# Routed expert tiles: row buffers freed once turned, a third accumulator, the expert number read earlier

**Profiler page.** The page is one execution under the profiler, slowest core; times in us unless marked ns, Lnnn a source line. Parts: engine busy times, 40 slices in busy tenths (PEclk is TensorE's granted clock), DMA queues, the critical chain, the costliest instruction groups (busy, mean ns, idle before and its releaser), DMA issues. The chain is left out here.

```text
span 4186.1 us, 45675 instructions
## 1 busy us (share of the span) xinstructions
PE 2655.5 (63%) x13636; PEld 2026.4 (48%) x13636; DVE 1939.6 (46%) x4885; ACT 956.3 (23%) x2074; POOL 964.8 (23%) x824
## 2 busy tenths in 40 slices
PE   0368888874499964499991333307886265587784
PEld 0346666762255543388881222206675243455552
DVE  8366666658566634001112777722222542344443
ACT  0112222213156620122220111102221010233331
POOL 0011111110000022300004000031112477566663
PEclk9975555557699975799996666658998577899997
DMA  6010000002534201445444000065544634576776
GB/s 237 8 33 0 0 0 0 0 11 53 79 52 59 36 7 58 157 160 192 164 164 146 8 8 0 8 224 187 189 167 176 246 130 149 111 119 113 114 120 152
DMA packets 248253, 401.69 MB, mean 96 GB/s; under 512 B 73388, under 2 KB 197240, under 8 KB 234280
## 3 DMA queue, kind: packets, MB, share of 16 engines
q1 hardware_dynamic: 195880, 310.33, 24.1%
q0 software_dynamic: 52224, 89.56, 10.3%
HBM read 256.54 MB, written 142.96 MB: 95 GB/s over the span
## 5 line engine op out<-in xcount | busy, mean ns | idle before, releaser
L1886 POOL DMA_INDIRECT scr_acc<-me_y,me_x x224 | 348.9, 1558 | 217.6 <-DMA scr_acc<-me_y,me_x 138.4
L1792 PE MATMUL banks<-me_w_all,me_xT 128*128 x896 | 252.7, 405 | 76.5 <-ACT me_xT L1825 57.1
L1053 DVE TENSOR_REDUCE ah_max<-banks 128x1 f32<-128x640 f32 (+4 forms) x224 | 208.1, 954 | 118.2 <-PE banks L942 117.8
L2169 PE MATMUL banks<-eg_xT,eg_w 128*128 128x256 f32 x1024 | 233.5, 387 | 6.8 <-DVE eg_xT L2202 3.5
L2181 PE MATMUL banks<-eg_w,eg_hT 128*128 128x256 f32 x1024 | 225.6, 379 | 0.0
L1034 ACT ACTIVATE ah_probs<-banks 128x512 f32<-128x512 f32 x336 | 191.5, 596 | 130.5 <-PE banks L973 79.8
L2043 POOL DMA_INDIRECT l_tc_y<-scr_y_slots,l_pos x96 | 93.2, 971 | 545.3 <-PEq L2032 516.7
L1792 PEld LDWEIGHTS banks<-me_w_all,me_xT 128*128 128x128 f32 x896 | 153.1, 190 | 134.7 <-issue 121.2
L2169 PEld LDWEIGHTS banks<-eg_xT,eg_w 128*128 128x128 f32 x1024 | 198.7, 195 | 37.0 <-issue 9.1
L1860 DVE SCALAR_TENSOR_TENSOR me_hid<-banks,me_w,me_silu 128x128 f32<-128x128 f32 x224 | 78.6, 351 | 295.6 <-ACT me_silu L1835 295.6
L1646 POOL DMA_INDIRECT scr_rows<-me_rows,rg_pos x192 | 184.8, 963 | 106.9 <-issue 61.8
(11 more groups left out here) (527 smaller groups left out, 5596.3 us busy)
## 6 DMA issues: line engine op xcount, KB each, us to landing
ec_w<-in_m_w SPq DMA_DIRECT2D x36, 1282.0 KB, 6.2
eg_w<-in_m_w SPq DMA_DIRECT2D x36, 1028.0 KB, 5.0
eg_w<-in_m_w SPq DMA_DIRECT2D x36, 1024.0 KB, 7.0
me_x<-scr_rows SPq DMA_DIRECT2D x224, 146.0 KB, 2.4
scr_slots<-ssm_zeros SPq DMA_DIRECT2D x5, 4096.0 KB
ec_x<-scr_slots SPq DMA_DIRECT2D x40, 512.0 KB, 6.6
me_w_all<-in_m_w SPq DMA_DIRECT2D x4, 3072.0 KB, 23.9
eg_x<-scr_slots SPq DMA_DIRECT2D x40, 256.0 KB, 6.9
```

What stands on the lines that cost most here:

```text
L1053: dve.tensor_reduce(mx[:, G % 2, qc, heads[0]:heads[0] + k], src, AX_X, ALU.max).then_inc(pair_free[n % 2], 1)
L1792: mm = pe.matmul(ps[:, 2 + i % 2, 0:2 * P], xT[:, i % 3, d], w, start=(d == 0), stop=(d == DC - 1))
L1886: pool.indirect_dma_start(g.scr_acc[i % NACC], at, y[:, i % YRING], None, compute_op=ALU.add).then_inc(added[i % NACC], 16)
L2169: mm = pe.matmul(ps[:, k % 4, 0:TS], wA[:, i % AHEAD, d * F + f * P:d * F + (f + 1) * P], xT[:, i % 2, d, :], start=(d == 0), stop=(d == D ...
```

**Starting point.**

| What | us |
|---|---|
| median of 3 runs (4187.86 to 4193.23) | 4190.34 |
| the profiled execution | 4188.09 |
| its span in the trace | 4186.1 |

**Computes.**

```python
comb = (one_hot(tki, E) * tkw[..., None]).sum(1)        # weights of the 8 chosen experts
g = silu(einsum('th,eih->tei', h, w_gate))
u = einsum('th,eih->tei', h, w_up)
routed = einsum('tei,ehi->th', g * u * comb[:, :, None], w_down)
return routed + shared
```

**Modification.**

`NACC` goes from 2 to 3: three accumulators in DRAM, cleared, used in turn, and read back. VectorE copies each tile's row numbers into a small buffer of its own (`me_ids`, 8 deep), from which the store takes them; a load of `me_x` waits for TensorE's turn of the old tile and VectorE's weight of it, no more for its store. TensorE reads the expert number of tile i + 1 behind the gate-up products of tile i, where it stood ahead of those of its own tile.

```diff
@@ -1472,7 +1472,7 @@
 
 
 ME, MW, MCAP, MT = 32, D + 32 + 4, SEQ * NB + P, NC * NB * 8 + 32
-RING, YRING, NACC = 8, 4, 2
+RING, YRING, IRING, NACC = 8, 4, 8, 3
 
 
 def route_and_scatter(nc, g, s, t):
@@ -1751,6 +1751,7 @@
         silu, hid = u.sb("me_silu", [P, 2, P]), u.sb("me_hid", [P, 2, P])
         hT = u.sb("me_hT", [P, 2, P])
         y = u.sb("me_y", [P, YRING, D])
+        ids = u.sb("me_ids", [P, IRING, 1], I32)
         x_loaded = [u.sem(f"me_x_loaded{i}") for i in range(RING)]
         added = [u.sem(f"me_added{i}") for i in range(NACC)]
         (const_loaded, xT_psum, xT_ready, gu_psum, silu_ready, picked, w_ready, hid_ready, hT_psum, hT_ready, y_psum, y_ready) = (
@@ -1763,8 +1764,8 @@
                 sp.dma_start(e_no[:], g.d["m2_marks"][:, ME:2 * ME]).then_inc(const_loaded, 16)
                 for i in range(MT):
                     if i >= RING:
-                        k = i - RING
-                        sp.wait_ge(added[k % NACC], 16 * (k // NACC + 1))
+                        sp.wait_ge(xT_psum, i - RING + 1)
+                        sp.wait_ge(w_ready, i - RING + 1)
                     at = sp.value_load(t.row[0:1, i:i + 1], min_val=0, max_val=ME * MCAP)
                     sp.dma_start(x[:, i % RING], g.scr_rows[bass.ds(at, P)]).then_inc(x_loaded[i % RING], 16)
 
@@ -1783,7 +1784,7 @@
                 def gate_up(i):
                     if i == 0:
                         pe.wait_ge(t.w_loaded, 16 * 4)
-                    expert[i % 4] = pe.value_load(t.expert_no[0:1, i:i + 1], min_val=0, max_val=ME - 1)
+                        expert[0] = pe.value_load(t.expert_no[0:1, 0:1], min_val=0, max_val=ME - 1)
                     pe.wait_ge(xT_ready, i + 1)
                     if i >= 2:
                         pe.wait_ge(hid_ready, i - 1)
@@ -1791,6 +1792,8 @@
                         w = t.w[:, bass.ds(expert[i % 4], 1), 2 * d * P:(2 * d + 2) * P].rearrange("p o n -> p (o n)")
                         mm = pe.matmul(ps[:, 2 + i % 2, 0:2 * P], xT[:, i % 3, d], w, start=(d == 0), stop=(d == DC - 1))
                     mm.then_inc(gu_psum, 1)
+                    if i + 1 < MT:
+                        expert[(i + 1) % 4] = pe.value_load(t.expert_no[0:1, i + 1:i + 2], min_val=0, max_val=ME - 1)
 
                 def turn_hidden(i):
                     pe.wait_ge(hid_ready, i + 1)
@@ -1850,6 +1853,10 @@
                     dve.scalar_tensor_tensor(pick[:, i % 2], e_no[:], t.expert[:, i:i + 1], x[:, i % RING, D:D + ME],
                                              ALU.is_equal, ALU.mult).then_inc(picked, 1)
                     dve.wait_ge(picked, i + 1)
+                    if i >= IRING:
+                        k = i - IRING
+                        dve.wait_ge(added[k % NACC], 16 * (k // NACC + 1))
+                    dve.tensor_copy(ids[:, i % IRING], x[:, i % RING, D + ME:D + ME + 1].bitcast(I32))
                     dve.tensor_reduce(wsel[:, i % 3], pick[:, i % 2], AX_X, ALU.add).then_inc(w_ready, 1)
 
                 def hidden(i):
@@ -1882,11 +1889,11 @@
                     pool.wait_ge(y_ready, i + 1)
                     if i >= NACC:
                         pool.wait_ge(added[i % NACC], 16 * (i // NACC))
-                    at = bass.IndirectOffsetOnAxis(x[:, i % RING, D + ME:D + ME + 1].bitcast(I32), axis=0)
+                    at = bass.IndirectOffsetOnAxis(ids[:, i % IRING], axis=0)
                     pool.indirect_dma_start(g.scr_acc[i % NACC], at, y[:, i % YRING], None, compute_op=ALU.add
                                             ).then_inc(added[i % NACC], 16)
                 for k in range(NACC):
-                    pool.wait_ge(added[k], 16 * (MT // NACC))
+                    pool.wait_ge(added[k], 16 * ((MT - 1 - k) // NACC + 1))
         u.round_end(swdge=True)
 
 
```

**Outcome.** The edit saved 2.6% of the run time.

The changed kernel took 4083.43 us (median of 4 runs, 4079.29 to 4084.25), the kernel before 4190.54 us beside it: a ratio of 0.9742, 95% interval 0.9726 to 0.9759. The forecast was 4095 us, range 4068 to 4140; the change is faster by 107 us.

What follows compares the result with a forecast made beforehand. The prediction took two waits for summing stores to pace the routed-expert stage, with GpSimd's floor next. 4190 - 109 (tiles) + 13 (third accumulator) = 4094 us; it predicted 4095 us, range 4068 to 4140.

Steps and rivals of the forecast that it cites:

- Two waits pace the stage: Routed-expert stage, 224 tiles at 2.44 us: GpSimd waits 138.4 us and SyncE 291.6 us for summing stores to land.
- The floor that remains: Routed-expert stage after the change: 1.95 us per tile, a little above GpSimd's 1.86 as transfers queue; 109 us less.
- the other two floors: Routed-expert stage, per tile: TensorE 1.73 us between gate-up groups where nothing holds it; DMA engines 1.7 us.
- The price of the third accumulator: At the end: six more additions take 9 us, the first transfer about 2 us; with 2 us of clearing, 13 us.
- the clearing: Clearing the third accumulator falls into the routing stage, whose scatter takes longer: 2 us.
- The register read: TensorE's expert-number read, 120.2 us of weight-load idle, falls into the gate-up products.
- VectorE's copy of row numbers: Routed-expert stage, on VectorE: about 0.2 us a tile, fits into its idle time.
- The way to slower: DMA engines set the pace, a tile takes 2.44 us again, only the added 13 us remain: 4203 us; slower 0.06.

**Why the prediction was right.**

**The main cause.** Two waits for the same stores held the kernel before, one close behind the other, and GpSimd's own pace of 1.86 us behind both. With a third accumulator alone a tile fell only from 2.44 to 2.26 us, because a row buffer was still held until its store had landed (4163.07 us, ratio 0.9943). With the rows reloaded early but two accumulators it did not fall at all, because a store still waited for the store two tiles before; that it rose to 2.51 us (4206.08 us, ratio 1.0043) has no explanation yet. With both gone it is 1.90 us, and the kernel takes 4083.43 us, ratio 0.9742. One gain of 24 us and one loss of 19 us, by medians beside their own runs of before, become a gain of 107 us when both parts act together. A third accumulator with sixteen row buffers, and nothing else of the change, took 4085.61 us: it is the two waits, not the way in which they were taken out.

**Two waits pace the stage: right.** The prediction named the wait of a store for the one two tiles earlier (138.4 us) and that of a reload for the store of its old tile (291.6 us) and treated them as one. It did not say that either part alone would give little. Its 4.5 to 5.3 us for a landing are the time until a later store can begin: in the four profiles that list landings they took 3.9 to 4.2 us in the median, and GpSimd's next store began later still. Both theories with which the experiments began, that one of the two waits was the cause, fell.

**The floor that remains: right in kind, 0.05 us too high.** The prediction put a tile at 1.95 us, a little above GpSimd's 1.86 us, because transfers would queue. Measured were 1.90 us, and 88% of the intervals are below 1.9 us: GpSimd issues one store behind the other, 1.56 us each and 0.30 us between. The DMA engines are busier, 0.89 of the time from 3640 to 3740 us where they were 0.70 before. But a store's landing now has three tiles of time, 5.7 us, and GpSimd waits only 3.2 us for landings in all; in the kernel with the register read alone put back, where the DMA engines are busy 0.87, a store lands in 4.0 us in the median and 5.8 at the most. This term is the miss: 224 x 0.05 = 11 us of the 12 us between the forecast of 4095 us and the 4083.43 us measured. Of the other two floors that it named, TensorE's stands close: TensorE is busy 95.63 of the same 100 us (the ends of its products are modelled). No run made GpSimd's stores cheaper, so what that would give is not shown.

**The price of the third accumulator: right.** 9 us for six more additions and 2 us for their first transfer were forecast; from the last store's start to the end it takes 10.7 us more, 1.9 of them ahead of the first addition. The kernel with the third accumulator alone shows the same, 57.6 us against 46.4. The 2 us forecast for the clearing can't be seen: the first store starts at 3597.0 us, and in the profiles of four other kernels with three accumulators between 3595.0 and 3599.0 us, in those of three with two accumulators between 3594.3 and 3598.3.

**The register read: credited, and worth nothing.** The prediction counted the 120.2 us of weight-load idle at the register read among what the change takes off TensorE. With the read alone put back the kernel took 4082.25 us, ratio 0.9746 (0.9723 to 0.9769). That idle time was in the main part of TensorE's wait for a stage paced elsewhere: without the read being moved it fell to 29.2 us once the two waits were gone, and the rest hides behind GpSimd.

**VectorE's copy of row numbers: right.** It takes 0.15 us a tile. What the prediction had not seen is that VectorE would wait 153.4 us for free result buffers, as the largest wait of the changed kernel. With eight of them in place of four that wait moved to the row numbers (172.4 us) and the time stayed, 4085.38 us: VectorE waits because GpSimd is slower, at whichever buffer fills first.

**The way to slower** did not come. It was that the DMA engines set the pace, because loads ahead and three open stores lengthen each other until a tile takes 2.44 us again. A tile at 1.90 us uses 0.89 x 1.90 = 1.7 us of the DMA engines, the 1.7 us that it used before.

**What to carry to other kernels.**

Where two waits for the same event stand in a loop, neither one's total need be what its removal gives: the other can take over soon, and an attempt with one alone (here -24 us and +19 us for parts that make -107 us together) says little about both. Work out the interval that each wait allows by itself and the floor of the busiest instruction stream behind them; the gain goes from the present interval to the highest one that is left. Read a large wait of an engine that runs ahead of the slowest one as a full buffer: more buffers only move it.

**What the runs showed of the hardware.**

GpSimd's next store began later after a landing than a copy on VectorE or ScalarE did. In two kernels with two accumulators and early reloads, one with the copies of results on VectorE, one with them on ScalarE, the same landing released a copy and a store; the store's instruction began 0.64 us after VectorE's copy in the median of 188 pairs and 0.65 us after ScalarE's in the median of 170. From a store to the second one after it, which waits for its landing, it took 4.33 us at the least and 5.02 us in the mean with VectorE's copies, where a landing took 4.2 us in the median.

Between two indirect stores GpSimd took 0.30 us in which no releaser shows, and the store's instruction 1.55 to 1.61 us in all of these kernels, whatever the load of the DMA engines (0.64 to 0.90 busy). The Trainium skill, page "SBUF — State Buffer", section "SBUF: two separate sides", says that GpSimd cannot write the descriptors of its DMAs while VectorE runs a copy from SBUF to SBUF in a two-port mode. The change adds one copy from SBUF to SBUF per tile, of one number per partition and 0.15 us; whether it runs in such a mode no profile shows. The store's instruction stayed at 1557 ns in the median. So no run here shows that rule at work. Nor does that copy tell apart the landings of 4.2 us with the results copied by VectorE from the 3.9 us with ScalarE: both kernels have it.
